# Key and query stacks by DRAM scratch in place of 32-row products, maxima added on TensorE, and new orders on every engine

### What does this kernel compute?

```python
xn = _layernorm(x)
s = _L0_attn_ref(xn, ...)      # delta = softplus(.), h = exp(dt*A)*h + dt*b*x, y = sum(h*c) + D*x; y @ Wout.T
g = _silu(_L0_ffn_ref(xn, ...))
x = x + s * g
xn = _layernorm(x)
s = _L1_attn_ref(xn, ...)      # 16 heads of 8, scores + pos_bias at the offsets, softmax, gate, Wout
g = _silu(_L1_ffn_ref(xn, ...))
x = x + s * g

# inside _L0_ffn_ref, h = _ln(x, ln1_g, ln1_b), 16 heads of 8
q = h @ Wq + bq; k = h @ Wk + bk; v = h @ Wv + bv
scores = jnp.where(causal, q @ k.T / hd ** 0.5, -inf)
a = softmax(scores) @ v @ Wo + bo + x
w = softmax over the top 2 of 8 of (h2 @ Wr + br)       # h2 = _ln(a, ln2_g, ln2_b)
moe = sum_e w_e * (gelu(h2 @ e_w1 + e_b1) @ e_w2 + e_b2)
return moe + a
```

### Which lines change?

- The three parts of queries and of keys are written to DRAM scratch as they are ready, and read back into the rows of the stack, 12 strided reads for layer 0 and 12 for each half of layer 1. A stack now has 8 copies side by side over a dimension of a head, so the order of the rows of the weights (`pads`) differs. The `stack` steps of PE and ACT are gone. Layer 0 makes its keys and queries in one product each for all 512 tokens.
- All `fill` steps are gone.
- The maxima are split on POOL, no longer on DVE. The turned maxima are added to the query stack by one more product on TensorE, and ACT writes it back.
- Stack and B/C rows have memory of their own now, and the B/C rows are read back early. The bias rows of layer 1 are made early, and their skewed load stands ahead of most B/C rows.
- ACT's tables are loaded by hand (`table`), and the loads of `front` are in two parts.
- All five orders are new.

```diff
+ROWS = 8
+TOP_HIGH, TOP_LOW = 6, 7
+MINUS_ONES = -(1.0 + 0xBF80 / 2.0 ** 23)
+TABLES = ("exp_and_others", "natural_log_exp_and_others", "gelu_and_others")
...
-        weights:0,3 weights:0,7 weights:0,2 weights:0,4 weights:0,6 bias:0 rest weights:0,0 weights:0,5 weights:0,1
-        bcw bcl:2 bcl:0 bcl:1 bcl:3 bcl:4 bcl:5 bcl:6 bcl:7 bcl:8 bcl:9 bcl:10 bcl:11 bcl:12 bcl:13 bcl:14 bcl:15
-        weights:1,0 weights:1,1 bias:6 weights:1,2 bias:7,3 bias:7,1 bias:7,0 bias:7,2 weights:1,3 weights:1,4
-        weights:1,5 weights:1,6 weights:1,7 upd:1,0 upd:1,1
+        x:0 x:1 front:0 front:1 rows bias:0 rest part:0,0,1,0 part:0,0,1,1 part:0,0,0,0 part:0,0,0,1 part:0,0,1,2
+        stk:0,0,1,0 stk:0,0,1,1 part:0,0,0,2 stk:0,0,0,0 stk:0,0,1,2 stk:0,0,0,1 bcw stk:0,0,0,2 bcl:0 bcl:1 bcl:2
+        bias:6 weights:0,0 weights:0,1 weights:0,2 weights:0,3 weights:0,4 weights:0,5 weights:0,6 weights:0,7
+        bias:7,0 bias:7,1 bias:7,2 bias:7,3 bcl:3 bcl:4 bcl:5 bcl:6 bcl:7 bcl:8 bcl:9 bcl:10 bcl:11 bcl:12 bcl:13
+        bcl:14 bcl:15 weights:1,0 weights:1,1 weights:1,2 weights:1,3 weights:1,4 weights:1,5 weights:1,6 part:1,0,1,0
+        part:1,0,0,0 part:1,0,0,1 weights:1,7 part:1,0,1,2 part:1,0,1,1 part:1,0,0,2 stk:1,0,1,0 stk:1,0,0,0
+        stk:1,0,0,1 stk:1,0,1,2 stk:1,0,1,1 part:1,1,1,0 part:1,1,0,1 part:1,1,0,2 part:1,1,1,1 part:1,1,0,0
+        part:1,1,1,2 stk:1,0,0,2 stk:1,1,1,0 stk:1,1,0,2 stk:1,1,0,0 stk:1,1,1,2 stk:1,1,1,1 stk:1,1,0,1 store:0
+        store:1
     """,
...
+        bvec turnhh:0 turnhh:1 projv:0,0 kproj:0 projv:0,1 qproj:0 turnx:0 bc delta bias:5,0 bias:5,1 max:0,0 max:0,1
+        max:0,2 max:0,3 turn:0,0,0 max:0,4 max:0,5 turn:0,0,1 max:0,6 max:0,7 turn:0,0,2 unit:0,0 unit:0,1 turn:0,0,3
+        unit:0,2 unit:0,3 pv:0,0 max:0,8 max:0,9 out:0,0,0 pv:0,1 max:0,10 max:0,11 unit:0,4 unit:0,5 out:0,0,1
+        max:0,12 unit:0,6 pv:0,2 unit:0,7 max:0,13 out:0,0,2 max:0,14 pv:0,3 max:0,15 turn:0,1,0 max:0,16 out:0,0,3
...
+        table:1 pads:0 pads:1 rates turnhh:0 turnhh:1 norm qk:0 kmid:0 turnx:0 qmid:0 bc delta bias:1 dA:0 dA:1 bias:3
+        dA:2 dA:3 turn:0,0,0 turn:0,0,1 turn:0,0,2 unit:0,0 unit:0,1 turn:0,0,3 unit:0,2 unit:0,3 osb:0,0,0 dA:4 dA:5
+        osb:0,0,1 unit:0,4 unit:0,5 dA:6 unit:0,6 osb:0,0,2 unit:0,7 osb:0,0,3 turn:0,1,0 flatT:0,0 unit:0,8 unit:0,9
...
+        consts qzero norm bias:1 bias:11 klast:0 ystart bias:13 pads residual mparts:0,0,0 mparts:0,0,1 mparts:0,0,2
+        mparts:0,0,3 stC:0 stC:1 mparts:0,1,0 stC:2 mparts:0,1,1 attout:0,0 unit:0,10 unit:0,11 mparts:0,1,2
...
+        zeros norm:0,0 norm:0,1 norm:1 bvec hh:0 hh:1 rates norm:2 projv:0,0 projv:0,1 kres:0 qk:0 bias:12 q2:0 dt
+        bias:2 bias:4 bias:5,0 bias:5,1 max:0,0 max:0,1 max:0,2 max:0,3 stB:0 max:0,4 max:0,5 stB:1 max:0,6 max:0,7
+        stB:2 scan:0 scan:1 stC:0 stC:1 max:0,8 max:0,9 max:0,10 max:0,11 out:0,0,0 scan:2 out:0,0,1 max:0,12 stC:2
+        max:0,13 out:0,0,2 max:0,14 max:0,15 max:0,16 out:0,0,3 max:0,17 max:0,18 attout:0,0 max:0,19 max:0,20
...
+        scr_parts0 = nc.dram_tensor("scr_parts0", [2, 3, P, T], BF16).ap()
+        scr_parts1 = nc.dram_tensor("scr_parts1", [HALVES, 3, P, HW + P], BF16).ap()
...
+                def part_out(l, a, qk, part):
+
+                    sync.wait_ge(((q_head, q_mid, q_last), (k_head, k_mid, k_last))[qk][part][l], a + 1)
+                    if a:
+                        sync.wait_ge(part_written[qk][part], 16 * (l + a))
+                    cols = (slice(0, T), (queries(l, a), half(a))[qk])[l]
+                    sync.dma_start(part_scr(l, a, qk, part), (qpart, kpart)[qk][part][:, cols])\
+                        .then_inc(part_written[qk][part], 16)
+
+                def stack(l, a, qk, part):
+
+                    if l == 0:
+                        sync.wait_ge(*((zeroed, 1) if qk else (queries_zero, 1)))
+                    else:
+                        sync.wait_ge(s2_ps[0], len(units[0]))
+                        if not qk:
+                            sync.wait_ge(queries_clear, 1)
+                    sync.wait_ge(part_written[qk][part], 16 * (l + a + 1))
+                    dst = (queries0, keys0)[qk] if l == 0 else keys1[:, :, 1 - a, :] if qk else queries1[:, :, tile(a)]
+                    src = part_scr(l, a, qk, part).rearrange("(r t) c -> r t c", t=PAIRS)
+                    for row in (Q_PARTS, K_PARTS)[qk][part]:
+                        sync.dma_start(dst[row:P:ROWS], src).then_inc(stacked1[a] if l else stacked0, 16)
...
-                def fill(n):
-
-                    pe.wait_ge(pool_const, POOL_CONSTANTS)
-                    for _ in range(n):
-                        nc.tensor.matmul(ps[:, OUT_BANK, :].rearrange("p (c t) -> p c t", c=4), ident_bf[:],
-                                         ident_bf[:].unsqueeze(1).to_broadcast([P, 4, P]), start=True, stop=True,
-                                         skip_group_check=True)
...
+                def all_keys():
+                    pe.wait_ge(hT_ready, HALVES)
+                    pe.wait_ge(pads_ready[0], 3)
+                    ring_wait(pe, ("kproj", 0))
+                    nc.tensor.matmul(ps[:, ring_bank(("kproj", 0)), :], wkp[:], hT[:], start=True, stop=True)\
+                        .then_inc(qk_ps[0], 1)
+
+                def all_queries():
+                    nc.tensor.matmul(ps[:, ring_bank(("kproj", 0)) + 1, :], wqp[:], hT[:], start=True, stop=True)\
+                        .then_inc(qk_ps[0], 1)
...
-                def spread_pair(l, a, t):
-                    pe.wait_ge(k_mid[l], a + 1)
-                    pe.wait_ge(k_rest[l], a + 1)
-                    pe.wait_ge(q_last[l][a], 1)
-                    ring_wait(pe, ("stack", l, a, t))
-                    bank, r, e = ring_bank(("stack", l, a, t)), slice(32 * (t % 4), 32 * (t % 4) + 32), t // 4
-                    ks, qs = half(a), queries(l, a)
-                    for i in range(3):
-                        nc.tensor.matmul(ps[:, bank, 0:HW], spread[r, e, 1, i, :], kpart[i][r, ks], start=(i == 0),
-                                         stop=(i == 2), skip_group_check=True)
-                    for i in range(3):
-                        ins = nc.tensor.matmul(ps[:, bank, HW:HW + qs.stop - qs.start], spread[r, e, 0, i, :],
-                                               qpart[i][r, qs], start=(i == 0), stop=(i == 2), skip_group_check=True)
-                    ins.then_inc(stack_ps[l], 1)
...
                 def turn_maxima(l, a, g):
                     pe.wait_ge(turn_in, G * a + g + 1)
                     small_bank("turn", l, a, g)
+                    nc.tensor.matmul(ps[:, SMALL_BANK, :].rearrange("p (t c) -> p t c", t=2), ident_bf[:],
+                                     queries0[:, 2 * g:2 * g + 2, half(a)], start=True, stop=False, skip_group_check=True)
                     for i in range(2 * HT):
-                        ins = nc.tensor.matmul(ps[:, SMALL_BANK, tile(i)], maxP[:, g % 2, i, :], ident_bf[:], start=True,
+                        ins = nc.tensor.matmul(ps[:, SMALL_BANK, tile(i)], maxP[:, g % 2, i, :], ident_bf[:], start=False,
                                                stop=True, skip_group_check=True)
                     ins.then_inc(small_ps, 1)
...
-                def pads():
-                    act.wait_ge(pool_const, 2)
-                    for e in range(2):
-                        nc.scalar.copy(grouped(identp, e), by_group(ident[:], e)).then_inc(pads_ready[0], 1)
-                    act.wait_ge(zeroed, 1)
-                    for qk, parts in enumerate((Q_PARTS, K_PARTS)):
-                        for i, places in enumerate(parts):
-                            for r in places:
-                                o = spread[:, :, qk, i, :].rearrange("p e (j r i) -> p e j r i", j=2, r=8)[:, :, :, r, :]
-                                nc.scalar.copy(o, row32[:].rearrange("p (e j i) -> p e j i", e=2, j=2))\
-                                    .then_inc(pads_ready[0], 1)
-                    act.wait_ge(front_loaded, 16)
...
+                def table(i):
+                    nc.scalar.preload_act_table_set(TABLES[i])
...
+                def minus_maxima(l, a, g):
+                    act.wait_ge(small_ps, small("turn", l, a, g))
+                    nc.scalar.copy(queries0[:, 2 * g:2 * g + 2, half(a)],
+                                   ps[:, SMALL_BANK, :].rearrange("p (t c) -> p t c", t=2)).then_inc(small_free, 1)
...
-                def read_pair(l, a, t):
-                    act.wait_ge(stack_ps[l], PAIRS * a + t + 1)
-                    bank = ring_bank(("stack", l, a, t))
-                    if l == 0:
-                        nc.scalar.activation(stack0[:, t, :, half(a)], ps[:, bank, :].rearrange("p (b k) -> p b k", b=2),
-                                             ACT.Identity, bias=ones48[:], scale=1.0).then_inc(stack_ready[0], 1)
-                    else:
```

(81 more changed lines are left out.)

387 lines of the change are left out of this document (190 added, 197 removed).

### What did one profiled run look like?

How to read it: one execution, slowest core, us unless ns; L and a number is a source line. 1 busy time by engine, 2 the same in 40 slices (tenths; PEclk the granted TensorE clock), 3 DMA queues, 4 the chain that set the end, 5 groups by cost and what they waited for, 6 DMA issues and landing times.

```text
span 233.9 us, 5022 instructions; the slowest of 8 cores (226.5 to 233.9 us)
## 1 busy us (share of the span) xinstructions
PE 212.3 (91%) x1794; PEld 151.7 (65%) x1794; DVE 163.3 (70%) x430; ACT 152.1 (65%) x291; POOL 57.9 (25%) x73
## 2 busy tenths in 40 slices
PE   0699999799999898999998989999799999999982
PEld 0276432244333444789997879998699888887861
DVE  5550006869999999989999967555686821398962
ACT  5279440965026998999997427747477767896740
POOL 5214281000001798484642224110010100000000
PEclk9999657999999999999999999999999999999996
DMA  5986500440000468686968597899940000000000
GB/s 103 261 294 189 169 32 11 134 138 0 3 0 0 66 70 181 107 157 77 147 112 169 58 185 144 158 267 311 258 167 1 3 1 3 0 3 0 3 14 11
DMA packets 13176, 23.43 MB, mean 100 GB/s; under 512 B 1440, under 2 KB 2344, under 8 KB 13152
## 3 DMA queue, kind: packets, MB, share of 16 engines
q1 hardware_dynamic: 13152, 23.11, 44.3%
HBM read 22.87 MB, written 0.24 MB: 99 GB/s over the span
## 4 chain that ended last, share of the span: by engine, by line
PE 53%; DMA 17%; DVE 12%; ACT 10%; issue 5%; SPq 1%; POOL 1%; DVEq 0%; ACTq 0%
PE ps L866 10%; DMA bias_kT<-scr 9%; DVE maxq L1371 5%; PE ps L837 5%; PE ps L841 5%; PE ps L776 5%; PE ps L753 4%; PE ps L668 4%; DMA stack_mem<-scr_bc 4%; PE ps L645 3%; PE ps L671 3%; ACT probs_all L997 3%; DMA xcur<-in_x 3%; PE ps L599 2%; PE ps L593 2%
## 5 line engine op out<-in xcount | busy, mean ns | idle before, releaser
L866 PE MATMUL ps<-w2s,mid 128*128 128x128 f32 x384 | 52.3, 281 | 0.4 <-ACT mid L1053 0.4
L866 PEld LDWEIGHTS ps<-w2s,mid 128*128 128x128 f32 x384 | 47.0, 192 | 4.6 <-issue 1.8
L1371 DVE TENSOR_REDUCE maxq<-ps 128x2 f32<-128x256 f32 (+3 forms) x32 | 24.5, 819 | 20.0 <-PE ps L708 19.9
L1053 ACT ACTIVATE mid<-ps,rest 128x256 f32<-128x256 f32 x64 | 26.9, 474 | 10.6 <-PE ps L837 10.5
L837 PE MATMUL ps<-h2T,w1s 128*128 128x256 f32 x128 | 30.2, 384 | 0.8 <-DVE bias_kT L1593 0.8
L1205 POOL TENSOR_TENSOR ssm<-ssm 128x512 f32<-128x512 f32 x16 | 23.6, 1475 | 29.5 <-DVE ssm L1470 29.4
L997 ACT ACTIVATE probs_all<-ps 128x768 f32<-128x768 f32 (+1 forms) x24 | 20.2, 882 | 12.2 <-PE ps L741 11.4
L837 PEld LDWEIGHTS ps<-h2T,w1s 128*128 128x128 f32 x128 | 23.4, 190 | 4.6 <-DVE bias_kT L1593 1.0
L1378 DVE CUSTOM_DVE_ANT_0 ssm<-ps,bias_kT 128x256 f32<-128x256 f32 (+1 forms) x32 | 16.1, 554 | 9.8 <-PE ps L715 7.3
L645 PE MATMUL ps<-ident_bf 128*128 128x512 bf16 x58 | 22.0, 441 | 0.0
L1005 ACT ACTIVATE ssm<-ssm,nmax 128x256 f32<-128x256 f32 (+1 forms) x32 | 17.4, 606 | 7.0 <-DVE nmax L1378 7.0
(11 more groups left out here) (217 smaller groups left out, 337.6 us busy)
## 6 DMA issues: line engine op xcount, KB each, us to landing
stack_mem<-scr_bc SPq DMA_DIRECT2D x16, 512.0 KB, 6.3
w1s<-in_w SPq DMA_DIRECT2D x16, 256.0 KB, 6.9
w2s<-in_w SPq DMA_DIRECT2D x16, 256.0 KB, 8.0
bias_kT<-scr SPq DMA_DIRECT2D x4, 1024.0 KB, 16.4
rest<-in_rest SPq DMA_DIRECT2D x1, 472.0 KB
front<-in_front SPq DMA_DIRECT2D x1, 309.0 KB, 4.7
bias_kT<-in_pos_biasT SPq DMA_DIRECT2D x1, 289.0 KB
xcur<-in_x SPq DMA_DIRECT2D x2, 128.0 KB, 4.2
```

The costliest lines, as they stand in the source:

```text
L866: ins = nc.tensor.matmul(ps[:, out_bank(l, a, e), tile(i)], mid[:, m + P * i:m + P * (i + 1)], w2s[:, e, ft, :], start=(ft == 0 and i == 0 ...
L1053: nc.scalar.activation(mid[:, m:m + HW], ps[:, bank, 0:HW], ACT.Gelu, bias=b1c[:, n:n + 1], scale=1.0).then_inc(mid_ready[0], 1)
L1371: ins = nc.vector.tensor_reduce(maxq[:, t // 2, t % 2, i % HT, :], ps[:, bank:bank + 2, c:c + keys_of(0, i)], AX.X, ALU.max)
```

### How fast was the old version?

| | before |
|---|---|
| time, median of 3 runs | 236.04 us (233.28 to 236.46) |
| profiled execution, span of its slowest core (4) | 233.9 us (all cores 226.5 to 233.9) |
| busy: PE / DVE / ACT / POOL | 212.3 / 163.3 / 152.1 / 57.9 us |
| mean granted TensorE clock of core 4 | 0.962 |
| fill products (58) | 22.0 us busy |
| 32-row products, both layers (96 + 96) | 13.8 + 12.5 us busy |
| stacks written by ACT (layer 0, layer 1) | 10.2 + 6.9 us busy |
| first product for the maxima of layer 0 | starts at 34.3 us |
| write to scratch of B and C (64 KB), of bias rows (40 KB) | land 1.6 us, 2.6 us after issue |
| reads back of B and C rows (512 KB each, 16) | land 6.3 us after issue |
| loads of the skewed bias, 4 of 1,024 KB | 21.06 us on the chain that ended last, 144.97 to 166.03 |
| one table load of ACT | 1.28 us |

### Did it help?

The kernel now needs 4.7% less time.

| | before | after |
|---|---|---|
| time, median (4 runs each) | 234.97 us (233.28 to 236.46) | 226.07 us (222.24 to 237.82) |
| ratio after / before | | 0.953, 95% interval 0.940 to 0.966 |
| profiled execution, slowest core | 233.9 us | 223.7 us |
| median span of the 8 cores | 228.7 us | 219.4 us |
| busy PE / DVE / ACT / POOL, core 4 | 212.3 / 163.3 / 152.1 / 57.9 us | 180.7 / 155.3 / 143.2 / 58.8 us |

The change makes the kernel 4.7% faster, about 11 us by the ratio; the forecast was 24 us. In some runs the cores of a die show a lower clock and the time is longer: the ratios, and the times from here on, leave such runs out, and the changed kernel then has 223.8 us from two of its four runs.

The account below looks back on a forecast made before the run. The prediction took the path through TensorE, busy in nearly every slice but not always usefully, as the bound. Earlier maxima 8, VectorE work 7 and layer-1 products 11 make 26 us; less 2 given back, 24, so 212 us, range 202 to 223.

Parts of the forecast that it names:

- Layer 1: forecast 11 us: Layer 1, full stretch from 164 to 216 us: the 32-row products go, all 16 pairs taking about 11 us.
- The scratch trip: Layer 1: the products of the experts were to cover the stacks' write to and read from scratch.
- the maxima start 8 us earlier: Start of layer 0: with stacks going through scratch, the last row is there at about 26 us; 8 us gained.
- one write and one read behind the last part: Layer 0 stacks: third part at 19 us, small write 1.6 to 2.6, strided read 6.3, last row at about 26.
- eight updates leave VectorE; the recurrence only changes places: I take 7: VectorE: eight updates of 739 ns and about 3 us of casts and differences leave, so 9 us; 7 taken.
- The early bias rows: I count nothing: Layer 1 bias rows: made early they remove a 21 us load wait; TensorE was busy beside it, so nothing counted.
- The 2 us given back: Taken off the 26 us sum: low clock in the idle start, extra table loads of 1.28 us, an uncovered end.
- The low clock: In the now idle start: a low clock, one of three costs sharing the 2 us given back.

### Why was the prediction wrong in size?

The direction was right: faster. The size was not: 212 us was forecast, with a range of 202 to 223, and the median of all four runs is 226.07 us (223.8 for those in the ratio of 0.953). The forecast added three terms: 8 us from an earlier first maximum of layer 0, 7 us from work that leaves VectorE, 11 us from the 32-row products that leave layer 1; it gave 2 us back.

**The main cause of the measured gain** is that the 32-row products left layer 1, where TensorE is nearly full. With 96 such products put back the kernel took 234.8 us, 0.9925 of the time before, and from the experts' first product to the end the median core took 137.8 us instead of 128.8, 9.0 us more. Of the three terms this one held; the other two, 15 us, brought about 2 in the medians of the stretches.

- **Layer 1: forecast 11 us, measured 9 to 10.** The experts-to-end stretch fell from 138.7 to 128.8 us. Reading 8.2 us for 12 of 16 pairs from a stretch in which TensorE is busy for 50.7 of 52 us, and scaling it, was the right way. The scratch trip stayed covered, as forecast: no engine of core 4 waits for a stack read in layer 1.
- **The step that failed: "the maxima start 8 us earlier".** They start 2.3 us later, at 33.9 us on the median core (on core 4, from which the forecast was read, 34.7 us against 34.3). The forecast costed one write and one read behind the last part. Even so its sum was short: 19 us, a write of 1.6 to 2.6 and a read of 6.3 give 26.9 to 27.9 us, not 26. A stack read by itself landed in 2.0 to 3.0 us on core 4, not 6.3. The trace has a queue there. The third key part is made on GpSimd behind a step of the bias rows that waits for a load until 15.6 us, and is ready at 22.8 us, not 19. The strided reads take SyncE about 0.6 us each to issue, and there are twelve. TensorE's list has the bias rows ahead of the maxima, for which it stood still 12.1 us. The new lists said so, and the forecast did not walk them. With the bias steps put behind the first maxima and the reads issued as parts came, the first maximum came at 30.05 us, so 3.9 us were order. What remains to the forecast 26.3 us (34.3 less 8) goes with the issues, by the trace of core 4: SyncE is issuing for 9.9 of the 10.4 us before the last read goes out, at 26.9 us, and that read lands 2.5 us later. No run changes how many reads there are. For this the Trainium skill, page "DMA: Bandwidth & Descriptors", section "Rules for kernel authors", says that spreading DMAs over issuing engines brings no bandwidth and only saves the sequencer's issue time; no run here spreads them.
- **The second step that failed: "eight updates leave VectorE; the recurrence only changes places: I take 7".** First maximum to experts fell by 4.45 us on the median core and by 6.6 on the best (58.3 to 51.7, core 7). The term was too large, and the mechanism is another. VectorE's busy time in that stretch fell by 13.4 us (52.1 to 38.7), and most of that became idle time: the maxima took 41.05 us instead of 35.6. And the place of the recurrence does count. With its first three states taken out from among the maxima and put behind the last one, the maxima took 36.45 us, no less than before the change, the experts began 5.1 us later, the stretch was 57.3 us, only 0.8 less than before the change, and the kernel took 227.7 us. So 3.65 of the 4.45 us go with the recurrence moved forward into VectorE's freed time, as far as this one other place shows; what paces the maxima now is not shown. That more than half of the 7 us came all the same is luck.
- **A head start is not a gain.** With stacks read sooner the first maximum came 3.9 us sooner, and the experts began at the same time: 87.2 us against 87.55. With a fourth buffer for the rows of B and C as well, the middle stretch took 57.85 us instead of 53.65, and with filler that kept the clock high 58.4 us. In these kernels about 5 us of VectorE's work on the bias rows stand inside the stretch instead of ahead of it: with the fourth buffer VectorE was busy there for 43.5 us instead of 38.7. Taking them out brought its busy time back to 38.6 us and gave only 1.35 us on the median core, as its waits for B and C rows in the stretch rose from 0.2 to 5.2 us. So the bias rows and these waits account for most of the loss in the traces, but no run separates them, and why the waits rose stays open. Adding a start-up saving in full to the sum was the error.
- **"The early bias rows: I count nothing".** In the old order that fits the trace, since TensorE was full beside the load (busy for all of the 18 us from 146 to 164 on core 4). In the new one, which has no work of layer 0 left to put beside layer 1, the early rows are needed: with them late, in the order I gave them, a kernel with early stacks and four such buffers took 238.1 us instead of 221.2, waiting for weights behind the bias load.
- **The 2 us given back** for a low clock, table loads and the end missed what two cores lost in the profiled execution: their last stretch was 5.3 and 7.8 us longer, with waits for rows of B and C, three in a ring and 8.6 us from issue to landing. With a fourth buffer as the only edit every core took 128.4 to 128.8 us for the last stretch, with loads as slow on these two cores (8.8 and 9.3 us), and the kernel 221.5 us. With three buffers, the profiled executions with filler and with the products put back had faster loads on these cores and no such loss, so it is not there in every run.
- **The low clock** was forecast as a small cost, and on the median core is: 0.50 for 17 to 20 us on every core from 21 to 24 us on, after TensorE had gone idle at 19. With filler products put back the kernel took 223.6 us, no less. One core had 1.00 throughout, and there the maxima took 39.5 us, the same as on the best core without filler, which had 0.50 for about 9 us of them. The Trainium skill, page "TensorE: Matmul & The Clock Gate", section "What's actually happening", says that the throttled state is the default and activity releases it; the filler run agrees, at 0.98 mean clock instead of 0.94. The kernel before agrees less simply: its clock fell to 0.50 at 24 to 27 us on core 4 with TensorE busy for all of these 3 us.

### What carries over to other kernels?

Where every engine runs a list, walk the new lists to the event you forecast: who stands ahead of it on each engine and in the DMA queue, and what does that one wait for? Removing instructions pays in full only where their engine is full; here the products counted as 11 us gave 9 to 10, while of 13.4 us of VectorE's work freed before the experts 4.45 arrived. Cut the spans of all cores at two or three events: it shows at once which term of a sum arrived, and which cores have a loss of their own.

### What did the runs show of the hardware that was not expected?

- The subtraction that makes a third key part took 2,850 ns on GpSimd for 128 x 512, but 672 ns for 128 x 256: twice the columns, 4.2 times the time. The size does not explain it. In the kernels that make this part ahead of the bias steps, the same instruction with the same input took 1.15 to 1.16 us for 128 x 512 on all eight cores, against 2.85 on all eight in the others. The slow one starts 0.05 us behind a reduction of VectorE over the bias rows (1.28 us) and runs beside it; the fast one runs beside a step of VectorE that reads `ps` (0.75 us). Which difference of the two places counts, no run separates.
- SyncE took 0.47 to 0.60 us to issue one strided read of 128 pieces, more than 0.36 us for a typical load of B and C rows with four times the bytes. The reads land 2.0 to 3.0 us after issue on core 4.
- The granted clock of the eight cores fell at different times in the same kernel: in the stretch of the maxima one core had a single dip of 3.4 us behind the first low phase, another three of 6.8 us. Their time from the first maximum to the experts was 51.7 and 59.6 us.
- The kernel before falls to 0.50 at 24 to 28 us with TensorE busy almost without a gap, in the 32-row products with filler between; the changed kernel with 128-row filler alone had 1.00 from 24 to 30 us on all eight cores. That the rows of the products make the difference is not shown.
